# Own rows of a GNN layer read transposed, the plan of edges made from counts, and further trips put at the period's end

### What is the reference?

```python
def layernorm(x): return (x - mean(x)) / sqrt(var(x) + 1e-5)

msgs = layernorm(x)[src]                                # 10000 nodes x 512, 10000 edges
deg  = segment_sum(1, dst)
mean_in = segment_sum(msgs, dst) / maximum(deg, 1)[:, None]
x = x + relu(concat([layernorm(x), mean_in]) @ w.T)     # w: 512 x 1024
xf = layernorm(x)
vals, idx = top_k(softmax(xf @ Wr + br), 2)             # 8 experts, 2 taken
cw = (one_hot(idx) * vals[..., None]).sum(1)
out = x + sum_e cw[:, e] * (relu(xf @ W1[e] + b1[e]) @ W2[e] + b2[e])   # 64 hidden columns each
```

### What does the change do?

- The host passes a second input, x transposed. A tile's columns of it are loaded (xt_in) and split into hi and lo without normalising; each column of the first half of w_gnn.T has its mean taken off ahead of the periods, and ScalarE multiplies the own product in z_ps by the reciprocal deviation before the messages' product is added to it. The normalising of own rows (xn) and its four transposes on TensorE are left out.
- b1 is copied into h_ps by ScalarE in each period, in place of a product with b1_rows on TensorE.
- The last quarter of the w2 product runs behind the transposes of xn2.
- A tile's second item stays where it was. Its further trips run at the end of each engine's period (on ScalarE ahead of mt_hi and of the next tile's first item, on GpSimd behind the gathers), with small tiles of their own (rel_t, stat_t, mv_t and so on).
- Ahead of the periods, all in_tile comparisons come first; a product with ones gives each tile's count, and the plan is made from it. The in_node comparisons, the histogram and the reciprocal degrees follow the plan, and loads of edges and gathers begin from the plan, each gather behind the part of the histogram that used its memory. Most of the lo halves of weights on GpSimd and the biases' halves on VectorE come later, between the first periods.

```diff
@@ -36,7 +36,7 @@
     return UNROLL // slots * k + c // slots
 
 
-def moe_gnn_kernel(nc, x, edges, dst, w_gnn, w_router, b_router, w1, b1, w2, b2, out):
+def moe_gnn_kernel(nc, x, xt, edges, dst, w_gnn, w_router, b_router, w1, b1, w2, b2, out):
     N, D = x.shape
...
+            def load_xt(k, c):
+                n = rows_of(k, c)
+                sync.dma_start(xt_in[:, c % 4, :, 0:n],
+                               xt[:, bass.ds(node_tile(k, c) * P, n)].rearrange("(a p) n -> p a n", p=P)
+                               ).then_inc(s_xt[c % 4], 16)
...
+            sync.wait_ge(s_pre, 20)
+            sync.wait_ge(s_list, 32)
+            for t in range(4):
+                load_edges(0, t)
             sync.wait_ge(s_wlo, KC)
...
             sync.wait_ge(s_pre, 22)
             sync.dma_start(deg_rows[:, :], deg_tab[:, :]).then_inc(s_deg, 16)
-            sync.wait_ge(s_list, 32)
+            sync.wait_ge(s_deg, 16)
+            for t in range(4):
+                load_rdeg(0, t)
...
+                        wait_apart(sync, (s_mthi, u + 1))
+                        load_edges(k, c + 4)
+                        load_rdeg(k, c + 4)
                         wait_apart(sync, (s_x1, u + 1))
                         load_x(k, c + 4)
+                        wait_apart(sync, (s_xtlo, u + 1))
+                        load_xt(k, c + 4)
...
-                    more_items(pool, v, items, c + 2, further, (), (),
-                               lambda n: message_lo(n, 1, False), split, later_trip)
+                    with pool.If(items > 1):
+                        second_item(pool, v, c + 2, further, lambda n: message_lo(n, 1, False))
                 if nx4:
-
+                    if isinstance(k, int) and c < 0:
+                        pool.wait_ge(s_hist, min(c + 5, 4))
                     gather(c % 2, edge[:, c % 4, :, :], s_edge[c % 4], 16 * (uses(k, c + 4, 4) + 1))
+                if nx2:
+                    more_trips(pool, v, items, further, (trips,), (trips,), split, later_trip)
...
+                if isinstance(k, int) and c == -3:
+                    weight_lo(6, 4 * KC)
...
                 act.wait_ge(s, 16)
+                if hi is wg_hi and c < KC:
+                    act.wait_ge(s_wc, c + 1)
                 act.activation(hi[:, c, :], w_stage[:, at, :], ACT.Copy).then_inc(s_whi, 1)
...
+                if cur:
+                    if isinstance(k, int) and c == 0:
+                        act.wait_ge(s_opened, 1)
+                    at_least(act, s_hg, u)
+                    act.activation(h_ps[:, :], b1_b[:, :], ACT.Copy).then_inc(s_biased, 1)
...
-                if nx2:
-                    more_trips(act, v, items, further, (trips,), (trips,), trip(v, 2), lambda j, n: trip(v, 3)(n))
+                if nx1:
+                    act.wait_ge(s_zk, u + 2)
+                    act.activation(z_ps[(c + 1) % 2][:, :], z_ps[(c + 1) % 2][:, :], ACT.Copy,
+                                   scale=scale[:, (c + 1) % 4, 0:1]).then_inc(s_zs, 1)
                 if nx2:
-                    act.wait_ge(s_xt, v + 1)
-
-                    act.activation(xt_hi[:, :, :], t13_ps[:, :].rearrange("p (c n) -> p c n", c=KC), ACT.Copy).then_inc(s_xthi, 1)
+                    act.wait_ge(s_xt[(c + 2) % 4], 16 * (uses(k, c + 2, 4) + 1))
+                    act.activation(xt_hi[:, :, :], xt_in[:, (c + 2) % 4, :, :], ACT.Copy).then_inc(s_xthi, 1)
                 if nx3:
-                    n = items_to(act, further, w)
-                    t = items_to(act, trips, w)
-                    guess_rstd(t, slice(0, LANES), w)
+                    guess_rstd(w, slice(0, LANES), w)
+                if cur:
+                    act.wait_ge(s_rt, ROUTE_STEPS * u + 2)
+                    act.activation(ex[:, :], lg[:, :], ACT.Exp, bias=neg_max[:, 0:1],
+                                   accum_out=ex_sum[:, 0:1]).then_inc(s_exp, 1)
                 if nx2:
+                    more_trips(act, v, items, further, (trips,), (trips,), trip(2), lambda j, n: trip(3)(n))
                     act.wait_ge(s_sum, act.snap(further) + (v + 1))
                     at_least(act, s_z, u + 1)
                     act.activation(mt_hi[:, c % 2, :, :], m_ps[:, :].rearrange("p (c n) -> p c n", c=KC), ACT.Copy,
                                    scale=1.0 / MSG_SCALE).then_inc(s_mthi, 1)
-                if cur:
-                    act.wait_ge(s_rt, ROUTE_STEPS * u + 2)
-                    act.activation(ex[:, :], lg[:, :], ACT.Exp, bias=neg_max[:, 0:1],
-                                   accum_out=ex_sum[:, 0:1]).then_inc(s_exp, 1)
                 if nx3:
-                    act.wait_ge(s_es, t * EDGE_STEPS + EDGE_STEPS)
-                    at_least(act, s_xt, w)
-                    act.activation(xn[:, :], x_in[:, (c + 3) % 4, :], ACT.Identity, bias=shift[:, 0:1],
-                                   scale=scale[:, 0:1]).then_inc(s_xn, 1)
-                    item_rows(n, (c + 3) % 2, 0, True)
-                    item_hi(n, (c + 3) % 2, 0, True)
-
-            act.wait_ge(s_small, 16 * 7)
+                    n = items_to(act, further, w)
+                    act.wait_ge(s_es, w * EDGE_STEPS + EDGE_STEPS)
+                    item_rows(n, (c + 3) % 2, 0, True, shift[:, (c + 3) % 4, 1:LANES], scale[:, (c + 3) % 4, 1:LANES])
+                    item_hi(n, (c + 3) % 2, 0, True, shift[:, (c + 3) % 4, 1:LANES], scale[:, (c + 3) % 4, 1:LANES])
...
+            for b, (c0, c1) in enumerate(blocks):
+                pe.wait_ge(s_block, b + 1)
+                for c in range(c0, c1):
+                    last = nc.tensor.matmul(y_ps[0:TILES, 0:1], in_tile[:, c, :], ones16[:, :],
+                                            start=(c == 0), stop=(c == EC - 1))
+                if b == 2:
+                    pe.wait_ge(s_wg[0], 16)
+                    pe.wait_ge(s_const, 11)
+                    for a in range(KC):
+                        mean = nc.tensor.matmul(z_ps[0][:, :], ones[:, :], w_stage[:, a, :],
+                                                start=a == 0, stop=a == KC - 1)
+                    mean.then_inc(s_wmean, 1)
+            last.then_inc(s_counted, 1)
             pe.wait_ge(s_const, 11)
             pe.wait_ge(s_pre, 10)
             nc.tensor.matmul(m_ps[0:1, 0:2 * TILES], count[:, :], before[:, :], start=True, stop=True).then_inc(s_span, 1)
             nc.tensor.matmul(m_ps[0:1, 256:257], fall[:, :], ones[0:SP_, 0:1], start=True, stop=True).then_inc(s_span, 1)
+            for b, (c0, c1) in enumerate(blocks):
+                pe.wait_ge(s_block, b + 5)
+                if b == 0:
+                    nc.tensor.matmul(h_ps[:, :], in_node[:, 0, :], in_node[:, 0:4, :].rearrange("p c n -> p (c n)"),
+                                     start=True, stop=True).then_inc(s_opened, 1)
+                for c in range(c0, c1):
+                    last = nc.tensor.matmul(r_ps[0:TILES, 0:P], in_tile[:, c, :], in_node[:, c, :],
+                                            start=(c == 0), stop=(c == EC - 1))
+                last.then_inc(s_hist, 1)
...
-                    product(z_ps[c % 2], mt_hi[:, c % 2, :, :], mt_lo[:, c % 2, :, :], wg_hi, wg_lo, KC, False, True).then_inc(s_z, 1)
+                    pe.wait_ge(s_zs, u + 1)
+                    product(z_ps[c % 2], mt_hi[:, c % 2, :, :], mt_lo[:, c % 2, :, :], wg_hi, wg_lo, KC, False, True, True).then_inc(s_z, 1)
...
-                    product(z_ps[(c + 1) % 2], xt_hi, xt_lo, wg_hi, wg_lo, 0, True, False)
+                    product(z_ps[(c + 1) % 2], xt_hi, xt_lo, wg_hi, wg_lo, 0, True, True).then_inc(s_zk, 1)
...
-                    product(y_ps, ht_hi, ht_lo, w2_hi, w2_lo, 0, False, True).then_inc(s_y, 1)
+                    product(y_ps, ht_hi, ht_lo, w2_hi, w2_lo, 0, False, True, chunks=range(KC - 1))
                 if cur:
                     pe.wait_ge(s_xn2, u + 1)
                     at_least(pe, s_x2lo, u)
                     transpose_rows(t2_ps, xn2[:, :]).then_inc(s_x2t, 1)
+                if prev:
+                    product(y_ps, ht_hi, ht_lo, w2_hi, w2_lo, 0, False, True, chunks=range(KC - 1, KC)).then_inc(s_y, 1)
                 if nx2:
-                    pe.wait_ge(s_xn, v + 1)
-                    at_least(pe, s_htlo, u)
-                    at_least(pe, s_xtlo, v)
-                    transpose_rows(t13_ps, xn[:, :]).then_inc(s_xt, 1)
                     at_least(pe, s_mtlo, v)
-                    sum_item(items_to(pe, further, v), 0, True)
-                    more_items(pe, v, items, c + 2, further, (), (),
-                               lambda n: sum_item(n, 1, False), lambda n: trip(n, ITEMS), lambda j, n: trip(n, 0))
+                    rows = ITEMS * (c % 2)
+                    sum_item(items_to(pe, further, v), 0, True, rows)
+                    with pe.If(items > 1):
+                        second_item(pe, v, c + 2, further, lambda n: sum_item(n, 1, False, rows))
...
-                    at_least(pe, s_hg, u)
```

(97 more changed lines are left out.)

223 lines of the change are left out of this document (117 added, 106 removed).

### What does the profiler show before the change?

How to read it: one execution, slowest core, us unless ns; L and a number is a source line. 1 busy time by engine, 2 the same in 40 slices (tenths; PEclk the granted TensorE clock), 3 DMA queues, 4 the chain that set the end, 5 groups by cost and what they waited for, 6 DMA issues and landing times.

```text
span 1313.3 us, 28551 instructions
## 1 busy us (share of the span) xinstructions
PE 1208.3 (92%) x6699; PEld 1009.3 (77%) x6700; DVE 949.9 (72%) x3417; ACT 598.2 (46%) x1294; POOL 349.4 (27%) x336
## 2 busy tenths in 40 slices
PE   3299999999999999999999999999999999887557
PEld 2178888888888888888888888888888888776445
DVE  9777777777777777777777777777777777666433
ACT  2354444444444444444444444445555554545421
POOL 7532112211221122112211222122322222333420
PEclk9999999999999999999999999999999999887759
DMA  4323222222232223222222222222222222221100
GB/s 131 91 72 95 73 76 69 93 73 74 69 92 72 76 69 93 72 75 69 93 74 74 69 93 69 78 69 77 78 84 70 69 77 70 79 75 50 44 29 25
DMA packets 73015, 97.75 MB, mean 74 GB/s; under 512 B 29463, under 2 KB 39654, under 8 KB 72880
## 3 DMA queue, kind: packets, MB, share of 16 engines
q1 hardware_dynamic: 58120, 50.80, 14.0%
q0 software_dynamic: 14176, 45.64, 11.2%
q10 hardware_dynamic: 584, 0.07, 0.0%
HBM read 75.95 MB, written 20.60 MB: 74 GB/s over the span
## 4 chain that ended last, share of the span: by engine, by line
PE 87%; DVE 5%; ACT 3%; issue 2%; POOL 1%; DMA 1%; POOLq 0%; ACTq 0%; DVEq 0%; SPq 0%
PE h_ps L744 18%; PE z_ps L664 11%; PE z_ps L662 11%; PE z_ps L663 11%; PE t_ps L685 8%; PE y_ps L663 5%; PE y_ps L664 5%; PE y_ps L662 5%; PE r_ps L738 5%; PE m_ps L674 4%; PE h_ps L755 2%; PE y_ps L717 1%; ACT msg_hi L563 1%; DVE in_node L793 1%; POOL msg_lo L477 1%
## 5 line engine op out<-in xcount | busy, mean ns | idle before, releaser
L477 POOL TENSOR_TENSOR msg_lo<-msg,msg_hi 128x512 f16<-128x512 f32 x116 | 134.5, 1161 | 828.8 <-ACT msg_hi L563 828.6
L447 POOL DMA_INDIRECT in_node<-in_x,edge x158 | 159.2, 1008 | 40.4 <-issue 33.7
L662 PE MATMUL z_ps<-wg_hi,xt_hi 128*128 128x512 f32 x316 | 132.0, 418 | 0.2 <-issue 0.2
L867 DVE BATCH_NORM_STATS2 stat_e<-in_node 128x6 f32<-128x512 f32 x174 | 111.9, 683 | 23.3 <-DMA in_node<-in_x,edge_further 15.5
L664 PE MATMUL z_ps<-wg_hi,mt_lo 128*128 128x512 f32 x316 | 125.6, 398 | 0.0
L664 PE MATMUL z_ps<-wg_hi,xt_lo 128*128 128x512 f32 x316 | 125.4, 397 | 0.0
L663 PE MATMUL z_ps<-wg_lo,xt_hi 128*128 128x512 f32 x316 | 125.4, 397 | 0.0
L662 PE MATMUL z_ps<-wg_hi,mt_hi 128*128 128x512 f32 x316 | 124.8, 395 | 0.5 <-issue 0.5
L663 PE MATMUL y_ps<-w_lo,ht_hi 128*128 128x512 f32 x316 | 125.1, 396 | 0.0
L664 PE MATMUL y_ps<-w_hi,ht_lo 128*128 128x512 f32 x316 | 125.0, 396 | 0.0
L663 PE MATMUL z_ps<-wg_lo,mt_hi 128*128 128x512 f32 x316 | 124.7, 395 | 0.0
(11 more groups left out here) (158 smaller groups left out, 2875.8 us busy)
## 6 DMA issues: line engine op xcount, KB each, us to landing
x_in<-in_x SPq DMA_DIRECT2D x78, 256.0 KB, 2.6
out<-o_sb SPq DMA_DIRECT2D x78, 256.0 KB, 2.0
rdeg<-deg_rows SPq DMA_DIRECT2D x79, 64.5 KB, 2.9
in_node<-in_x,edge POOLq DMA_INDIRECT x158, 3.9
w_stage<-in_w_gnn SPq DMA_DIRECT2D x2, 1024.0 KB, 8.1
w_stage<-in_w SPq DMA_DIRECT2D x2, 1024.0 KB, 5.1
edge<-edge_list SPq DMA_DIRECT2D x79, 2.0 KB, 1.8
in_node<-in_x,edge_further POOLq DMA_INDIRECT x16, 3.5
```

The lines of the kernel that those rows point to most:

```text
L447: pool.indirect_dma_start(out=raw[:, slot, a, :], out_offset=None, in_=x[:, :], in_offset=bass.IndirectOffsetOnAxis(ap=edges[:, a, 0:1], a ...
L477: pool.tensor_tensor(msg_lo[:, a, :], msg[:, a, :], msg_hi[:, a, :], op=ALU.subtract).then_inc(s_mlo, 1)
L662: nc.tensor.matmul(bank[:, :], hi[:, c, :], w_hi[:, w_from + c, :], start=start and c == 0, stop=False)
L867: dve.bn_stats(stat_e[:, a, :], raw[:, slot, a, :]).then_inc(s_es, 1)
```

### How long did it take before?

| | before |
|---|---|
| median of 3 runs (lowest to highest) | 1316.65 us (1314.07 to 1317.25) |
| profiled execution: its time, its span | 1314.92 us, 1313.3 us |
| busy TensorE, VectorE, ScalarE, GpSimd | 92%, 72%, 46%, 27% |
| mean granted clock of TensorE | 0.968 |
| chain of waits: TensorE, VectorE, ScalarE | 87%, 5%, 3% |
| one period, from the b1 product at 601.12 us to the next at 615.71 us | 14.59 us |
| last 213 us: TensorE waits for msg_lo of GpSimd | 44.7 us in 14 waits, the longest 9.9 us |

### What happened to the run time?

The kernel now needs 2.5% more time.

The changed kernel took 1349.39 us (median of 4 runs, 1347.25 to 1350.92) against 1316.95 us before: a ratio of 1.025, 95% interval 1.0229 to 1.0271. It is 32 us slower; I had forecast 45 us faster.

A forecast was written before the change was run, and what follows sets the result against it. The prediction took TensorE to bound the middle of the kernel. It summed 1316.7 - 50 (middle periods) - 7 (start) + 13 (late trips) to about 1272 us, with a range of 1248 to 1294 us.

The forecast's parts named there:

- only TensorE's own list sets a period in the middle: From 600 to 1000 us TensorE is always busy; only fewer or shorter TensorE instructions shorten the period of about 14.6 us.
- 0.65 us less in each of about 76 periods, 50 us: Middle periods: dropping four transposes and the b1 product, less the cost of splitting the w2 product, saves 50 us.
- the b1 product, put at the 0.31 us: Middle periods: the product putting b1 into h_ps holds TensorE's queue for 0.31 us, counted as saved each period.
- their 0.43 us: Middle periods: the four transposes of xn leave TensorE, worth 0.43 us of the 0.87 us for eight.
- the 0.09 us that I had put: Middle periods: splitting the w2 product around the transposes adds a change between kinds of product, costing 0.09 us.
- The scaling and the bias copy stand well ahead of their use: Every period: the scaling of z_ps and the bias copy are new work but stand well ahead of their use.
- 7 us gained at the start: Start: 13 us of in_node comparisons leave the chain ahead of the plan; statistics still await reciprocal degrees, so 7 us gained.
- 3 to 4 us more in each of four late tiles, 13 us given back at the end: End: TensorE waits nearly a whole trip behind its hidden products, about 3 to 4 us per tile, 13 us lost.
- The rival that I named: Own-column copy delays VectorE's routing: 0.7 us wait every period, trips 25 us dearer, about 1335 us; chance of slower 0.08.

### Why was the prediction wrong?

**Main cause.** The forecast held that only TensorE's own list sets a period in the middle. It priced the move of the further trips at 13 us in the late tiles and at nothing in all the others, since VectorE kept about as much work as before. That step failed. The change put the code of a tile's further trips between routing and the gated hidden rows, and there VectorE's loop of four periods also closes. Jumping over the trips costs VectorE 0.34 to 0.84 us in a period, and TensorE did not wait for that; the jump directly followed by the loop's closing costs it 3.2 to 3.5 us. There TensorE waited 1.72 to 2.15 us for the gated rows, 31.1 us in 16 waits, and behind three of these waits, not behind the other 13, it also ran for a while at a granted clock of 0.50, 1.2 GHz. With the trips alone put back into the middle of the period on all engines the kernel took 1299.56 us instead of 1349.39 us. In the profiled executions the move cost 39 us in the 71 periods behind the first w2 product (1051.8 us against 1012.5 us) and 11 us from there to the end. That it was VectorE's part of the move follows from its loop: closed elsewhere, with the trips left at the period's end, the pause ahead of the gated rows went. The other parts of the change together are 1.2% faster than the kernel before (ratio 0.988, 0.9861 to 0.9899).

**Why the closing is so dear there.** It depends on what lies between the jump and the closing: with the loop closed some 20 instructions behind the jump, in the same order of instructions, the long pause ahead of the gated rows went, and about 0.9 us came up at the new place. That kernel still took 1338.88 us, since TensorE then waited for VectorE there. Another place of the loop in the code memory changed nothing (1354.01 us). The profile names no releaser for the pause, but its DMA records point to a fetch of instructions: in each of the 16 long pauses exactly one packet of 8192 bytes on an instruction queue starts, 1.1 to 1.4 us into the pause, and the gated rows start 2.05 to 2.24 us behind it. Of the 49 shorter pauses at this place only three hold such a packet. None of the 16 pauses of 0.75 to 0.82 us at the loop's closing holds one in the kernel before, and none in the kernel with the trips put back. The records do not say which engine a packet is for, and no run took the fetch away, so that the pause is this fetch is likely and not shown. The Trainium skill, page "Runtime: NRT & Kernel Launch", section "Instruction fetch mechanics", says that a taken branch to code outside the engine's two fetched pages must wait for a fetch; the 3.48 us pause, with no wait for data and one such packet in it, agrees with that.

**"0.65 us less in each of about 76 periods, 50 us."** Right in kind, too large in size. Undisturbed periods went from 14.59 us to 13.98 to 14.10 us, about 0.54 us. The term that was mis-sized is the b1 product, put at the 0.31 us for which it held the queue. From the first product into h_ps to the next group of hidden products it was 1.14 us before and 1.02 to 1.12 us after, so leaving it out gave 0.02 to 0.12 us, since the router's products and the hidden products ahead of them got longer; why they did was not tried. The transposes gave more than their 0.43 us (0.87 us for eight before, 0.36 us for four after), and splitting the w2 product cost the 0.09 us that I had put. The late tiles with a second item gained only 0.06 us (15.01 to 14.95 us), since TensorE now waits 0.37 to 0.45 us there for xn2. Two moves of the change bring that about together, and no run parts them: ScalarE's bias copy, which takes 0.52 us of its list ahead of the second item's rows and of xn2, and the last quarter of the w2 product, 0.70 us of work that TensorE used to have ahead of the transposes of xn2. With the trips back, the 71 periods gained 31.7 us.

**"The scaling and the bias copy stand well ahead of their use."** True: TensorE waits for neither. What the forecast left out is that the copy delays all that stands behind it in ScalarE's list, as just told.

**"7 us gained at the start."** The step that failed was to follow only the table of degrees. The first w2 product came 11.7 us later. Three things that the change moved end close together: the table's store stands behind w2's load and takes 7.58 us; w2's load waits for GpSimd's lo halves, which stand behind the gathers; and those halves hold VectorE's first instructions where these come early enough to meet them. With the store first, and with the weights earlier, the time stayed (1348.35 us and 1348.54 us); with both and memory of its own for w2, on top of the trips put back, 2.7 us came back, which is near the noise, and the first statistics were then held for 6.4 us by GpSimd's subtractions. That the biases' halves, 3.8 us on VectorE between the first periods, make up much of what is left was not tried.

**"3 to 4 us more in each of four late tiles, 13 us given back at the end."** Right in sum and in cause, not in its parts. TensorE's wait for the first message of a trip rose from 3.44 us to 7.25 to 7.30 us. Four late periods took 2.4 to 3.2 us more and the long one behind them 3.3 us, and the end lost 14.5 us.

**The rival that I named, a wait for the gated hidden rows in every period, 1335 us.** The engine and the tile were right, the cause and the rhythm were not: I blamed the copy of own columns, which would delay every period; the waits stand only where the loop closes, in one period of four, and they went when the trips were moved back with the copy left as it was.

### What carries over to other kernels?

Code that is nearly always skipped is not free where it stands: count the jump, and above all a jump right ahead of a loop's closing, as time on that engine, and put both where the engine has slack, not on the short chain between two busy engines. When TensorE has no idle time, a shorter list for it only pays as far as the next engine's chain also has room; look for that room in the timeline, period by period, ahead of counting matmuls. At the start, when several transfers and engines are moved past one another, follow all that end near the same moment: freeing one of them alone showed nothing here. And an instruction that holds a queue for 0.31 us need not be worth 0.31 us: look at what the ones behind it take once it is gone.

### What did the runs show of the hardware?

- A pause of 2.14 us of TensorE was followed by matmuls 0.43 us apart instead of 0.23 us, eight in a row, at a granted clock of 0.50, 1.2 GHz, so that the wait cost nearly twice its length (17.89 us for a period of 14.0 us). That came behind three of 16 such waits. The other 13, of 1.72 to 2.15 us, left the granted clock at 1.00 and cost about their own length (16.05 us with a wait of 1.83 us).
- A loop's closing on VectorE cost 0.75 to 0.9 us with work between it and the last jump, and 3.2 to 3.5 us right behind a jump, the jump included. One 8192-byte packet on an instruction queue started in each of the 16 long pauses.
- GpSimd and VectorE held each other up: VectorE's 0.23 us instruction took 6.44 us while GpSimd subtracted, and one of GpSimd's subtractions of 1.26 us took 12.14 us (28.53 to 40.67 us, with the weights put earlier), while VectorE compared in_node (28.66 to 39.54 us). The Trainium skill, page "GPSIMD Engine Reference", section "1. Specifications", says that GpSimd shares its interfaces to SBUF with VectorE, and that they contend when VectorE's instruction is in a two-port mode or has two inputs from SBUF. The trace agrees that they hold each other up, and shows that the hold can last over a whole row of instructions; which of the two conditions held, it does not tell.
